# A two-layer transformer block on one core: routing and inversion a step sooner, comparison tables in bf16, and a sum of two products moved from VectorE to GpSimd

## The chip, the cores and the metric

The kernel runs on one core of a Trainium2 chip. The metric is the device time of one execution in microseconds (us); lower is better. A core has five engines with a program each: TensorE (PE, with its weight loads PEld), VectorE (DVE), ScalarE (ACT), GpSimd (POOL) and SyncE (SP, which only issues DMAs). They run side by side and wait for one another on semaphores; each executes its own instructions strictly in the order in which they are written.

## The reference, cut to what matters

The input is 4096 tokens of width 256. Layer 0 has a delta-rule attention and then two rounds of a mixture of experts; layer 1 has a linear attention and one round of another mixture with 8 experts. The change touches the mixtures. One round of layer 0 is

```python
for j in range(C):                                   # C = 2 rounds
    gate = xf @ router_W[j] + router_b[j]
    _, ids = top_k(gate + gate_bias[j], 2)           # 6 experts, two are picked per token
    weights = softmax over the two picked gates
    h = xf @ exp_Wup[e] + exp_bup[e]                 # for each expert e
    h = silu(h @ exp_Wg[e] + exp_bg[e]) * h
    combined = sum of weights * (h @ exp_Wdown[e] + exp_bdown[e])
    s = (xf @ share_Wup + share_bup).reshape(-1, 2, 256)   # two shared units, all tokens
    s = silu(s @ share_Wg + share_bg) * s
    share_out = (s @ share_Wdown + share_bdown).sum(axis=1)
    xf = rmsnorm(xf + combined + share_out) * norm_w[j]
```

Both shared units have the same `share_Wdown`, so their gated products can be summed before that multiplication.

## The kernel before

The stages follow one another: attention of layer 0 (`a_...`), the two rounds of the first mixture (`b_...`, called round 0 and round 1), the attention of layer 1 (`m_...`), and the second mixture (`d_...`, with `dispatch_...` for its routing).

A round is a row of 37 steps, j = 0 to 36, of 512 tokens each: 8 "new" steps (first shared unit, tile 0 to 7), 8 "old" steps (j = 8 to 15: second shared unit, the same tiles read back from DRAM), and 21 "sort" steps (j = 16 to 36: the blocks of tokens sorted by expert). A step turns its 512 rows (8 transposes), multiplies by the gate and up matrices in three fp32r passes each (12 matmuls of 512 columns each), forms the gated product, and multiplies by the down matrix. New steps have no down multiplication: they leave their gated product in `shared`. An old step forms its own product in `gs`, adds `shared` to it (L1390 to L1393, the semaphore is `joined`), rounds it into a high part on ACT (`m_hi`, `rounded_product`) and a low part on DVE (`m_lo`, L1396), and PE multiplies both by the down matrix.

All engines walk the same list, software-pipelined by hand. In turn j (`turn_steps`), `now` is step j, `after` is step j + 1 and `third` is step j + 2; PE does gate(after), turn(third), up(after), down(now). DVE and ACT do their share of the same three steps in a written order.

Routing is threaded into the old steps by three constants (L66). `routing_vector` picks the two experts of every token on DVE (some 30 small dependent operations) with two exponentials on ACT in between, at the end of turn `ROUTE_AT` = 7. In turn `COUNT_AT` = 8 PE counts the tokens per expert (`counts`), and DVE computes ranks and slots (`ranks_vector`, `places_vector`). The slot table is then inverted, so that each slot knows its token: in four quarters DVE compares slot numbers with a row of consecutive numbers and writes one-hot tables in bf16 (`hot_vector`: `b_hot_at`, L1519, 16 x 84 elements; `b_hot_in`, L1520, 16 x 128), POOL multiplies the first by the tile number (`hot`, L1557) and ACT by the partition number (`hot_part`, L1234), and PE multiplies the tables (`inverse`, L1147) at the end of turns `INVERT_AT` = 9 to 12. `index_vector` then makes the lists of rows.

POOL issues the 84 indirect gathers (`gathers`, L1567, four per block into `got`) and the 84 indirect scatters (`scatters`, L1574, from `sent` to DRAM) of a round. The first gathers wait for the lists (`gather_at`) and for the transposes of the last old step, which free the buffers of `got`. Blocks are gathered six ahead (`AHEAD`). A scatter waits for the block's result (`o`), and DVE's next write to the same of two `sent` buffers waits for the scatter to land.

The second mixture has the same routing (`dispatch_vector`, L2119 and L2120) but does it with nothing else beside it.

Of the kernel before, what the change touches and what calls it, by code (L numbers as in the profile page):

```python
# [14 lines left out]
P = 128  # L15
N, D = 4096, 256
KD = D // P
NT = N // P
TB = 512
NB = N // TB  # L20
# [15 lines left out]
AHEAD = 6  # L36
# [26 lines left out]
NQB, NQD = NBB * QB, NBD * QB  # L63
STEPS, LB, WM = 2 * NB + NBB, 2 + NBB, KD * D
OUTS = STEPS - NB
ROUTE_AT, COUNT_AT, INVERT_AT = NB - 1, NB, NB + 1  # L66
COLS = PICKS * NT
DISP = {}
_n = 0
# [94 lines left out]
def mid(vec, n):  # L164

    return vec.unsqueeze(1).broadcast_to([P, n, vec.shape[1]])


def spread(cols, w):

    return cols.unsqueeze(2).broadcast_to([P, cols.shape[1], w])
# [1139 lines left out]
def b_vector(v, b, s, link, r, rnd):  # L1311
# [70 lines left out]
    def gated(st):  # L1382
        for o in range(KD):
            v.wait_ge(r.sg.sem, r.sg.at(st.i, o + 1))
            v.wait_ge(r.up_ps.sem, r.up_ps.at(st.i, o + 1))
            gs = product_of(b, st)[:, o, :]
            v.scalar_tensor_tensor(gs, B[o][:, :], b_bias(b, st, 0, o), gs, ALU.add, ALU.mult).then_inc(r.m.sem, 1)  # L1387
        if st.out is None:
            return
        if st.kind == "old":  # L1390
            for o in range(KD):
                v.wait_ge(r.m.sem, r.m.at(st.i, o + 1))
                v.tensor_tensor(b.gs[:, o, :], b.gs[:, o, :], b.shared[:, st.n % NB, o, :], ALU.add).then_inc(r.joined.sem, 1)  # L1393
        for o in range(KD):
            v.wait_ge(r.m_hi.sem, r.m_hi.at(st.out, o + 1))
            v.tensor_tensor(b.m_lo[st.par][:, o, :], b.gs[:, o, :], f32(b.m_hi[st.par][:, o, :]), ALU.subtract).then_inc(r.m_lo.sem, 1)  # L1396
# [118 lines left out]
def hot_vector(v, b, r, rnd, j):  # L1515
    cs = slice(j * COLS // 4, (j + 1) * COLS // 4)
    if j:
        v.wait_ge(r.inverse.sem, r.inverse.at(4 * rnd + j - 1))
    v.tensor_tensor(b.hot_at[:, :, :], mid(b.disp[:, DISP["iotaq"]][:, 0:NQB], COLS // 4), spread(b.at_f[:, cs], NQB), ALU.is_equal).then_inc(r.hot_at.sem, 1)  # L1519
    v.tensor_tensor(b.hot_in[:, :, :], mid(b.disp[:, DISP["iota"]], COLS // 4), spread(b.in_f[:, cs], P), ALU.is_equal).then_inc(r.hot_in.sem, 1)  # L1520


def inverted_vector(v, b, link, r, rnd, j):
# [21 lines left out]
def b_gpsimd(g, b, s, r, dram, rnd):  # L1545
# [8 lines left out]
    def hot(j):  # L1554
        cs = slice(j * COLS // 4, (j + 1) * COLS // 4)
        g.wait_ge(r.hot_at.sem, r.hot_at.at(4 * rnd + j))
        g.tensor_tensor(b.hot_id[:, :, 0, :], b.hot_at[:, :, :], spread(b.disp[:, DISP["turn"]][:, cs], NQB), ALU.mult).then_inc(r.hot_turn.sem, 1)  # L1557

    def gathers(k):
        kg = rnd * NBB + k  # L1560
        if k >= 4:
            g.wait_ge(r.gT_ps.sem, r.gT_ps.at(first_sort(kg - 4)))
        else:
            g.wait_ge(r.gT_ps.sem, r.gT_ps.at(rnd * STEPS + 2 * NB - 1))
        for c in range(QB):
            q = k * QB + c
            g.indirect_dma_start(b.got[:, kg % 4, c, :], None, dram.rows[rnd], bass.IndirectOffsetOnAxis(b.gather_i[:, q:q + 1], 0)).then_inc(r.gathered[kg % 4].sem, 16)  # L1567
# [8 lines left out]
    for t in range(NB):  # L1576
        if rnd == 0:
            rs(t)
        else:
            rms_gpsimd(g, b, r, 0, t)  # L1580
    for j in range(4):
        hot(j)
    g.wait_ge(r.gather_at.sem, r.gather_at.at(rnd))
    for k in range(AHEAD):
        gathers(k)
    g.wait_ge(r.scatter_at.sem, r.scatter_at.at(rnd))
    for k in range(NBB):
# [481 lines left out]
def dispatch_vector(v, b, s, link, r, E, nblk):  # L2069
# [46 lines left out]
    v.wait_ge(r.xh.sem, r.xh.at(NB - 1))  # L2116
    for j in range(4):
        cs = slice(j * COLS // 4, (j + 1) * COLS // 4)
        v.tensor_tensor(b.hot_at[:, cs, :], mid(table("iotaq")[:, 0:nq], COLS // 4), spread(b.at_f[:, cs], nq), ALU.is_equal).then_inc(r.hot_at.sem, 1)  # L2119
        v.tensor_tensor(b.hot_in[:, cs, :], mid(table("iota"), COLS // 4), spread(b.in_f[:, cs], P), ALU.is_equal).then_inc(r.hot_in.sem, 1)  # L2120
    v.wait_ge(r.inverse.sem, r.inverse.at(0))
    v.tensor_copy(b.found, b.bank[2][:, 0:2 * nq]).then_inc(link.sem, 1)
    v.wait_ge(link.sem, link.next())
# [274 lines left out]
def program(nc, d, out):  # L2398
    ctx = ExitStack()
    with ctx:  # L2400
# [3 lines left out]
        def sb(scope, name, shape, dt=F32):  # L2404
            return scope.enter_context(nc.sbuf_tensor(name, shape, dt))[(slice(None),) * len(shape)]
# [80 lines left out]
        b.router = {kind: sb(after_a, "router_" + kind, [P, KD, E1 if kind == "D" else E0]) for kind in ("B0", "B1", "D")}  # L2486
        b.disp = sb(after_a, "disp", [P, NDISP])
        b.before, b.every = sb(after_a, "before", [P, P], BF16), sb(after_a, "every", [P, P], BF16)
        b.logits, b.r_z, b.r_t, b.r_one, b.r_two = (sb(after_a, n, [P, NT, EP]) for n in ("logits", "r_z", "r_t", "r_one", "r_two"))
        b.r_top, b.r_ga, b.r_gb = (sb(after_a, "r_" + n, [P, NT]) for n in ("top", "ga", "gb"))  # L2490
        b.p_stats, b.p_mv = ([sb(after_a, f"p_{n}{i}", [P, CT, w]) for i in range(2)] for n, w in (("stats", 6), ("mv", 2)))
# [2 lines left out]
        def dispatch_buffers(scope, name, E, nblk):  # L2494
# [6 lines left out]
            b.n_blocks, b.first_block, b.last_block = (sb(scope, n + what, [P, E]) for what in ("n_blocks", "first_block", "last_block"))  # L2501
            b.past, b.expert_f = sb(scope, n + "past", [P, nblk, E]), sb(scope, n + "expert_f", [P, nblk])
            b.where = sb(scope, n + "where", [P, E, NT])
            b.slot_f, b.in_f, b.at_f = (sb(scope, n + what, [P, COLS]) for what in ("slot_f", "in_f", "at_f"))
            b.slot_i, b.in_i, b.at_i = (sb(scope, n + what, [P, COLS], I32) for what in ("slot_i", "in_i", "at_i"))
            b.found, b.source, b.padding = (sb(scope, n + what, [P, w]) for what, w in (("found", 2 * nq), ("source", nq), ("padding", nq)))

# [138 lines left out]
        def vector_b(v, link):  # L2646
# [4 lines left out]
            v.tensor_copy(b.before, b.disp[:, DISP["before"]]).then_inc(link.sem, 1)  # L2651
            v.wait_ge(link.sem, link.next())
            v.tensor_copy(b.every, b.ones[:, :]).then_inc(link.sem, 1)
            v.wait_ge(link.sem, link.next())
            v.tensor_scalar(bB.junk[:, 0, :], bB.junk[:, 0, :], float(NS), None, ALU.mult).then_inc(link.sem, 1)
            v.wait_ge(link.sem, link.next())
# [240 lines left out]
```

## Time and profile before

| what | us |
|---|---|
| median of 3 runs (2326.99 to 2327.37) | 2327.17 |
| the profiled execution, its own time | 2324.75 |
| its span, first to last instruction | 2323.0 |

| engine | busy us | share of the span |
|---|---|---|
| PE | 1851.0 | 80% |
| PEld | 1596.7 | 69% |
| DVE | 1448.5 | 62% |
| POOL | 1048.0 | 45% |
| ACT | 981.7 | 42% |

The profile records each instruction with its start, its duration and the source line; "L1557" is line 1557 of the kernel before. The span is 1.75 us short of the profiled execution's own time. The shares are means over stages of different kinds: round 0 lies at about 700 to 1118 us, round 1 at 1120 to 1553, the second mixture's routing at 1922 to 1970.

### The profile page before, as it was taken

What the parts mean: (1) busy time and instruction counts of PE and PEld (TensorE: products, weight loads), DVE (VectorE), ACT (ScalarE), POOL (GpSimd) and SP (SyncE); (2) the same over time, 40 slices, a digit from 0 to 9 for tenths busy, and PEclk for the clock granted to TensorE, in tenths of its full rate; (3) what the DMA queues carried; (4) which work ended last, traced back from release to release, by engine and by line L of the source; (5) the groups of instructions that cost most, each with busy time, mean ns of one, the idle gap of its engine ahead of it and who ended that gap; (6) DMA issues with size and microseconds to landing.
All of it is one profiled execution on the core that took longest, in us unless ns stands there. A gap on an engine that the chain in (4) does not pass through costs nothing.

```text
span 2323.0 us, 30851 instructions
## 1 busy us (share of the span) xinstructions
PE 1851.0 (80%) x10946; PEld 1596.7 (69%) x10946; DVE 1448.5 (62%) x2506; ACT 981.7 (42%) x1882; POOL 1048.0 (45%) x1108
## 2 busy tenths in 40 slices
PE   3799999999987979999387999955777352899990
PEld 2788888888876768887366888753555352799990
DVE  3555446544426687776467777656886687566556
ACT  4244333433222334555353355435655121566652
POOL 0122223222211026777210377753666693777735
PEclk7999999999996989999688999987888655899995
DMA  5000000000031214666333066654000012566726
GB/s 190 1 1 10 9 9 9 0 9 9 10 128 59 91 44 114 194 197 189 116 118 107 21 197 202 180 174 130 28 0 1 9 56 73 160 189 191 183 92 227
DMA packets 140367, 216.45 MB, mean 93 GB/s; under 512 B 25682, under 2 KB 98644, under 8 KB 137300
## 3 DMA queue, kind: packets, MB, share of 16 engines
q1 hardware_dynamic: 115284, 146.68, 19.6%
q0 software_dynamic: 24960, 68.19, 10.5%
q8 instruction: 69, 1.13, 0.2%
q14 instruction: 54, 0.44, 0.1%
HBM read 157.12 MB, written 57.16 MB: 92 GB/s over the span
## 4 chain that ended last, share of the span: by engine, by line
PE 42%; POOL 19%; issue 16%; DVE 12%; ACT 7%; DMA 3%; SPq 0%; POOLq 0%; DVEq 0%; ACTq 0%
PE bank L144 24%; POOL got L1567 6%; POOL b_kept L1574 5%; PE bank L1851 5%; PE bank L390 2%; DMA got<-b_kept 2%; PE bank L401 1%; PE bank L398 1%; POOL a_aTm L795 1%; POOL pd_gh L2008 1%; PE bank L2235 1%; DVE d_back L2383 1%; PE bank L1088 1%; PE bank L1097 1%; DVE x L2387 1%
## 5 line engine op out<-in xcount | busy, mean ns | idle before, releaser
L155 POOL TENSOR_TENSOR spare_g<-neg_half 128x1 f32<-128x1 f32 x96 | 28.2, 294 | 612.7 <-ACT a_sg L492 153.6
L144 PE MATMUL bank<-gT_hi,w_hi 128*128 128x512 f32 x592 | 253.0, 427 | 3.2 <-DVE gT_lo L1380 3.2
L144 PE MATMUL bank<-gT_lo,w_hi 128*128 128x512 f32 x592 | 242.7, 410 | 0.0
L144 PE MATMUL bank<-gT_hi,w_lo 128*128 128x512 f32 x592 | 242.3, 409 | 0.0
L1574 POOL DMA_INDIRECT b_kept<-sent,b_scatter_i x168 | 174.2, 1037 | 61.0 <-issue 49.7
L1567 POOL DMA_INDIRECT got<-b_rows,b_gather_i x168 | 169.4, 1008 | 70.8 <-issue 50.0
L1380 DVE TENSOR_TENSOR gT_lo<-bank,gT_hi 128x512 fp32r<-128x512 f32 x148 | 96.4, 686 | 125.6 <-ACT gT_hi L1205 79.5
L1230 ACT ACTIVATE m_hi<-gs 128x512 fp32r<-128x512 f32 x116 | 73.0, 633 | 176.5 <-DVE gs L1387 108.0
L144 PE MATMUL bank<-w_hi,m_hi 128*128 128x256 f32 x464 | 131.3, 283 | 11.6 <-DVE sent L1409 11.6
L144 PEld LDWEIGHTS bank<-gT_hi,w_lo 128*128 128x128 f32 x592 | 116.6, 197 | 29.2
L144 PEld LDWEIGHTS bank<-gT_hi,w_hi 128*128 128x128 f32 x592 | 117.9, 199 | 25.8 <-DVE gT_lo L1380 3.3
L2209 POOL DMA_INDIRECT d_kept<-d_sent,d_scatter_i x92 | 103.8, 1129 | 67.0 <-DVE d_sent L2351 45.7
L144 PEld LDWEIGHTS bank<-gT_lo,w_hi 128*128 128x128 f32 x592 | 117.8, 199 | 22.4
L144 PE MATMUL bank<-w_hi,m_lo 128*128 128x256 f32 x464 | 130.9, 282 | 0.0
L144 PE MATMUL bank<-w_lo,m_hi 128*128 128x256 f32 x464 | 130.6, 282 | 0.0
L795 POOL TENSOR_TENSOR a_aTm<-a_aT,masks 128x512 f32<-128x512 f32 x56 | 71.1, 1280 | 118.1 <-PE bank L390 93.3
L2204 POOL DMA_INDIRECT d_got<-d_rows,d_gather_i x92 | 101.7, 1106 | 32.5 <-issue 27.7
L2344 DVE TENSOR_TENSOR d_m_lo<-bank,d_m_hi 128x512 fp32r<-128x512 f32 x92 | 61.5, 689 | 78.8 <-ACT d_m_hi L2299 78.8
L1557 POOL TENSOR_TENSOR b_hot_id<-b_hot_at,disp 128x1344 bf16<-128x1344 bf16 x8 | 35.4, 4420 | 161.5 <-DVE b_hot_at L1519 161.5
L144 PE MATMUL bank<-v_hi,d_m_hi 128*128 128x256 f32 x368 | 106.0, 288 | 0.9 <-DVE d_sent L2351 0.9
L144 PE MATMUL bank<-v_lo,d_m_hi 128*128 128x256 f32 x368 | 104.2, 283 | 0.0
L144 PE MATMUL bank<-v_hi,d_m_lo 128*128 128x256 f32 x368 | 104.2, 283 | 0.0
(436 smaller groups left out, 5770.6 us busy)
## 6 DMA issues: line engine op xcount, KB each, us to landing
w_raw<-in_units SPq DMA_DIRECT2D x92, 256.0 KB, 3.3
v_raw<-in_units SPq DMA_DIRECT2D x23, 1024.0 KB, 5.0
w_raw<-b_folded SPq DMA_DIRECT2D x44, 256.0 KB, 3.6
b_rows<-x SPq DMA_DIRECT2D x16, 512.0 KB, 3.0
got<-b_rows SPq DMA_DIRECT2D x16, 512.0 KB, 3.9
got<-b_kept SPq DMA_DIRECT2D x16, 512.0 KB, 5.5
close_back<-b_kept SPq DMA_DIRECT2D x16, 512.0 KB, 8.7
d_back<-d_kept SPq DMA_DIRECT2D x16, 512.0 KB, 5.2
```

The lines of the kernel that those rows point to most:

```text
L144: ins = pe.matmul(out, a, b, start=first and n == 0, stop=last and n == of - 1)
L390: ins = pe.matmul(B[1][:, chunk(c)], b.aTm[l % 2][:, chunk(c)], b.xx[:, chunk(c)], start=True, stop=True)
L795: g.tensor_tensor(four(b.aTm[l % 2][:, :]), four(b.aT[:, :]), mid(b.maskT[:, l, :], CT), ALU.mult).then_inc((s.aTm if l else s.aTm0).sem, 1)
L1230: act.activation(b.m_hi[st.par][:, o, :], b.gs[:, o, :], ACT.Copy).then_inc(r.m_hi.sem, 1)
L1380: v.tensor_tensor(b.gT_lo[st.par][:, f, :], B[6 + f][:, :], f32(b.gT_hi[st.par][:, f, :]), ALU.subtract).then_inc(r.gT_lo.sem, 1)
L1557: g.tensor_tensor(b.hot_id[:, :, 0, :], b.hot_at[:, :, :], spread(b.disp[:, DISP["turn"]][:, cs], NQB), ALU.mult).then_inc(r.hot_turn.sem, 1)
L1567: g.indirect_dma_start(b.got[:, kg % 4, c, :], None, dram.rows[rnd], bass.IndirectOffsetOnAxis(b.gather_i[:, q:q + 1], 0)).then_inc(r.gath ...
L1574: g.indirect_dma_start(dram.kept[rnd], bass.IndirectOffsetOnAxis(b.scatter_i[:, q:q + 1], 0), b.sent[kg % 2][:, c, :], None).then_inc(r.sc ...
L1851: ins = pe.matmul(out, a, w, start=n == 0, stop=last and n == len(lhs) - 1)
L2204: g.indirect_dma_start(b.got[par][:, c, :], None, rows, bass.IndirectOffsetOnAxis(b.gather_i[:, k * QB + c:k * QB + c + 1], 0)).then_inc(r ...
L2209: g.indirect_dma_start(kept, bass.IndirectOffsetOnAxis(b.scatter_i[:, k * QB + c:k * QB + c + 1], 0), b.sent[k % 2][:, c, :], None).then_i ...
L2344: v.tensor_tensor(b.m_lo[k % 2][:, o, :], B[o][:, :], f32(b.m_hi[k % 2][:, o, :]), ALU.subtract).then_inc(r.m_lo.sem, 1)
```

## The change

Five edits. The three constants go down by one, so routing, count and inversion come one turn sooner. The row of consecutive numbers (`iota`, `iotaq`) and the two slot tables that are compared with it (`in_f`, `at_f`) become bf16, in both mixtures; two casts make the former once. The addition of `shared` leaves DVE's `gated` and becomes `join` on POOL. POOL's list is written turn by turn: `join(after)` for every old step, `hot` in turns 7 to 10, and the first 16 gathers ahead of the last `join`. The remaining gathers and scatters follow as before.

```diff
-ROUTE_AT, COUNT_AT, INVERT_AT = NB - 1, NB, NB + 1
+ROUTE_AT, COUNT_AT, INVERT_AT = NB - 2, NB - 1, NB
...
-        if st.kind == "old":
-            for o in range(KD):
-                v.wait_ge(r.m.sem, r.m.at(st.i, o + 1))
-                v.tensor_tensor(b.gs[:, o, :], b.gs[:, o, :], b.shared[:, st.n % NB, o, :], ALU.add).then_inc(r.joined.sem, 1)
...
-    v.tensor_tensor(b.hot_at[:, :, :], mid(b.disp[:, DISP["iotaq"]][:, 0:NQB], COLS // 4), spread(b.at_f[:, cs], NQB), ALU.is_equal).then_inc(r.hot_at.sem, 1)
-    v.tensor_tensor(b.hot_in[:, :, :], mid(b.disp[:, DISP["iota"]], COLS // 4), spread(b.in_f[:, cs], P), ALU.is_equal).then_inc(r.hot_in.sem, 1)
+    v.tensor_tensor(b.hot_at[:, :, :], mid(b.iotaq[:, 0:NQB], COLS // 4), spread(b.at_f[:, cs], NQB), ALU.is_equal).then_inc(r.hot_at.sem, 1)
+    v.tensor_tensor(b.hot_in[:, :, :], mid(b.iota, COLS // 4), spread(b.in_f[:, cs], P), ALU.is_equal).then_inc(r.hot_in.sem, 1)
...
+    def join(st):
+        for o in range(KD):
+            g.wait_ge(r.m.sem, r.m.at(st.i, o + 1))
+            g.tensor_tensor(b.gs[:, o, :], b.gs[:, o, :], b.shared[:, st.n % NB, o, :], ALU.add).then_inc(r.joined.sem, 1)
...
-    for j in range(4):
-        hot(j)
-    g.wait_ge(r.gather_at.sem, r.gather_at.at(rnd))
-    for k in range(AHEAD):
+    for j, now, after, third in turn_steps(rnd):
+        if third is not None and third.kind == "sort" and third.k == 0:
+            g.wait_ge(r.gather_at.sem, r.gather_at.at(rnd))
+            for k in range(4):
+                gathers(k)
+        if after is not None and after.kind == "old":
+            join(after)
+        if COUNT_AT <= j < COUNT_AT + 4:
+            hot(j - COUNT_AT)
+    for k in range(4, AHEAD):
         gathers(k)
...
+        b.iota, b.iotaq = sb(after_a, "iota", [P, P], BF16), sb(after_a, "iotaq", [P, NQD], BF16)
...
-            b.slot_f, b.in_f, b.at_f = (sb(scope, n + what, [P, COLS]) for what in ("slot_f", "in_f", "at_f"))
+            b.slot_f = sb(scope, n + "slot_f", [P, COLS])
+            b.in_f, b.at_f = (sb(scope, n + what, [P, COLS], BF16) for what in ("in_f", "at_f"))
...
+            v.tensor_copy(b.iota, b.disp[:, DISP["iota"]]).then_inc(link.sem, 1)
+            v.wait_ge(link.sem, link.next())
+            v.tensor_copy(b.iotaq, b.disp[:, DISP["iotaq"]][:, 0:NQD]).then_inc(link.sem, 1)
+            v.wait_ge(link.sem, link.next())
```

The same replacement of the comparison's operands stands in `dispatch_vector`. `spread` repeats one column along the innermost axis, `mid` repeats a whole row.

The order of POOL's instructions in round 0, from the last reciprocal root of the new steps to the first scatters. Before:

```order
L155 TENSOR_TENSOR spare_g<-neg_half 128x1
L1550 TENSOR_SCALAR p_rs<-p_mv 128x4
L1552 TENSOR_TENSOR p_rs<-p_rs,neg_half 128x4
L1557 TENSOR_TENSOR b_hot_id<-b_hot_at,disp 128x16x84 x4
L1567 DMA got<-b_rows,b_gather_i 128x256 x28
L1574 DMA b_kept<-sent,b_scatter_i 18944x256 x4
```

and in the changed kernel, from the fourth table product (the `x6` are the sums of steps 12, 13 and 14, the `x2` that of step 15):

```order
L1553 TENSOR_TENSOR b_hot_id<-b_hot_at,disp 128x16x84
L1558 TENSOR_TENSOR gs<-gs,shared 128x512 x6
L1568 DMA got<-b_rows,b_gather_i 128x256 x16
L1558 TENSOR_TENSOR gs<-gs,shared 128x512 x2
L1568 DMA got<-b_rows,b_gather_i 128x256 x12
L1575 DMA b_kept<-sent,b_scatter_i 18944x256 x4
```

Ahead of that piece, each of the four table products has one pair of sums in front of it. The first gather now stands behind the sum of step 14, and the sum of step 15 behind 16 gathers.

The order of DVE's instructions in round 0, from the gated product of the last new step (step 7) to the start of routing and behind it. Before:

```order
L1387 SCALAR_TENSOR_TENSOR shared<-bank,bias_cols,shared 128x512 x2
L1380 TENSOR_TENSOR gT_lo<-bank,gT_hi 128x512 x2
L1387 SCALAR_TENSOR_TENSOR gs<-bank,bias_cols,gs 128x512 x2
L1393 TENSOR_TENSOR gs<-gs,shared 128x512 x2
L1396 TENSOR_TENSOR m_lo<-gs,m_hi 128x512 x2
L1364 TENSOR_TENSOR w_lo<-w_raw,w_hi 128x512
L834 TENSOR_TENSOR r_z<-logits,rows 128x32x6
```

and in the changed kernel, from the same `shared` product on and with the three operations ahead of it:

```order
L1380 TENSOR_TENSOR gT_lo<-bank,gT_hi 128x512 x2
L1364 TENSOR_TENSOR w_lo<-w_raw,w_hi 128x512
L1387 SCALAR_TENSOR_TENSOR shared<-bank,bias_cols,shared 128x512 x2
L834 TENSOR_TENSOR r_z<-logits,rows 128x32x6
L844 TENSOR_REDUCE r_top<-r_z 128x32
L846 TENSOR_TENSOR r_t<-r_z,r_top 128x32x6
```

Routing now stands directly behind the last new step's product and in front of the whole first old step (step 8); the pair of sums (L1393) is no longer on DVE, and between `gs` and `m_lo` of an old step DVE has nothing to do but wait.

## Rows read from the trace of the kernel before

**Rows 1.** The page's chain that ended last, by engine.
```profile
PE 42%; POOL 19%; issue 16%; DVE 12%; ACT 7%; DMA 3%; SPq 0%; POOLq 0%; DVEq 0%; ACTq 0%
```

**Rows 2.** Window: length, busy us (count) of PE, PEld, DVE, ACT, POOL; round 0's sort stage.
```profile
889.00:1120.00 231.00, 214.91 (x1295) 187.32 (x1293) 160.26 (x251) 112.58 (x197) 171.91 (x168) 0.98 0.63 181
```

**Rows 3.** Timeline of POOL: start, us, instruction [idle before <- releaser]; round 0's sort stage.
```profile
889.58 1.22 POOL L1567 DMA_INDIRECT got<-b_rows,b_gather_i  x1 [10.13 <-PE bank L1088]
...
910.85 0.94 POOL L1567 DMA_INDIRECT got<-b_rows,b_gather_i  x1 [0.30 <-issue]
...
926.73 1.00 POOL L1574 DMA_INDIRECT b_kept<-sent,b_scatter_i  x1 [0.30 <-issue]
...
1106.67 0.97 POOL L1574 DMA_INDIRECT b_kept<-sent,b_scatter_i  x1 [3.57 <-DVE sent L1409]
```

**Rows 4.** Timeline of DVE, turns 13 and 14 of round 0: two plain old steps.
```profile
889.06 1.29 DVE L1380 TENSOR_TENSOR gT_lo<-bank,gT_hi 128x512 fp32r<-128x512 f32 x2 [2.76 <-ACT gT_hi L1205]
890.27 0.74 DVE L1387 SCALAR_TENSOR_TENSOR gs<-bank,bias_cols,gs 128x512 f32<-128x512 f32 x1
891.61 0.75 DVE L1387 SCALAR_TENSOR_TENSOR gs<-bank,bias_cols,gs 128x512 f32<-128x512 f32 x1 [0.60 <-PE bank L144]
...
898.85 1.29 DVE L1380 TENSOR_TENSOR gT_lo<-bank,gT_hi 128x512 fp32r<-128x512 f32 x2 [2.10 <-ACT gT_hi L1205]
```

**Rows 5.** Timeline of DVE, from step 7's product to the first tables of round 0.
```profile
802.30 1.49 DVE L1387 SCALAR_TENSOR_TENSOR shared<-bank,bias_cols,shared 128x512 f32<-128x512 f32 x2
...
813.37 0.35 DVE L834 TENSOR_TENSOR r_z<-logits,rows 128x192 f32<-128x192 f32 x1
...
836.45 1.56 DVE L1519 TENSOR_TENSOR b_hot_at<-disp,b_at_f 128x1344 bf16<-128x1344 f32 x1
837.93 2.29 DVE L1520 TENSOR_TENSOR b_hot_in<-disp,b_in_f 128x2048 bf16<-128x2048 f32 x1
```

**Rows 6.** Chain that ended last: start, us, what; end of turns 9 and 11, round 0.
```profile
846.04 2.40 PE bank L1147 x16
...
868.35 1.21 DVE gs L1393 x2
869.58 0.63 ACT m_hi L1230
870.22 1.31 ACT b_hot_id L1234
871.66 1.32 PE bank L1147 x16
```

**Rows 7.** The page: POOL's sum-like row of layer 0's attention (128x512, two inputs).
```profile
L795 POOL TENSOR_TENSOR a_aTm<-a_aT,masks 128x512 f32<-128x512 f32 x56 | 71.1, 1280 | 118.1 <-PE bank L390 93.3
```

**Rows 8.** Timeline of POOL and DVE, turn 11 of round 0.
```profile
863.00 4.42 POOL L1557 TENSOR_TENSOR b_hot_id<-b_hot_at,disp 128x1344 bf16<-128x1344 bf16 x1 [8.10 <-DVE b_hot_at L1519]
866.26 0.74 DVE L1387 SCALAR_TENSOR_TENSOR gs<-bank,bias_cols,gs 128x512 f32<-128x512 f32 x1
```

**Rows 9.** Round 1: its first table product in the chain, its first gather on POOL.
```profile
1279.09 2.40 PE bank L1147 x16
...
1322.75 1.09 POOL L1567 DMA_INDIRECT got<-b_rows,b_gather_i  x1 [10.05 <-PE bank L1088]
```

**Rows 10.** Timeline of the second mixture's routing: DVE's tables, POOL's product.
```profile
1940.82 1.69 DVE L2119 TENSOR_TENSOR d_hot_at<-disp,d_at_f 128x1472 bf16<-128x1472 f32 x1
...
1942.43 2.29 DVE L2120 TENSOR_TENSOR d_hot_in<-disp,d_in_f 128x2048 bf16<-128x2048 f32 x1
...
1942.59 4.63 POOL L2160 TENSOR_TENSOR d_hot_id<-d_hot_at,disp 128x1472 bf16<-128x1472 bf16 x1 [24.66 <-DVE d_hot_at L2119]
...
1944.63 4.13 DVE L2119 TENSOR_TENSOR d_hot_at<-disp,d_at_f 128x1472 bf16<-128x1472 f32 x1
```

**Rows 11.** Timeline of DVE: end of the setup's small operations, and the next one.
```profile
692.31 0.49 DVE L1601 SCALAR_TENSOR_TENSOR bias_all<-junk,row_sign 128x256 fp32r<-128x256 f32 x1
704.19 0.18 DVE L1063 COPY bias_cols<-cols 128x16 f32<-128x16 f32 x1 [11.39 <-PE bank L1048]
```

More of the change, by code:

```diff
@@ L2118, in dispatch_vector @@
         cs = slice(j * COLS // 4, (j + 1) * COLS // 4)
-        v.tensor_tensor(b.hot_at[:, cs, :], mid(table("iotaq")[:, 0:nq], COLS // 4), spread(b.at_f[:, cs], nq), ALU.is_equal).then_inc(r.hot_at.sem, 1)
-        v.tensor_tensor(b.hot_in[:, cs, :], mid(table("iota"), COLS // 4), spread(b.in_f[:, cs], P), ALU.is_equal).then_inc(r.hot_in.sem, 1)
+        v.tensor_tensor(b.hot_at[:, cs, :], mid(b.iotaq[:, 0:nq], COLS // 4), spread(b.at_f[:, cs], nq), ALU.is_equal).then_inc(r.hot_at.sem, 1)
+        v.tensor_tensor(b.hot_in[:, cs, :], mid(b.iota, COLS // 4), spread(b.in_f[:, cs], P), ALU.is_equal).then_inc(r.hot_in.sem, 1)
     v.wait_ge(r.inverse.sem, r.inverse.at(0))
```

## The prediction, on record before the changed kernel ran

> **What bounds the kernel now.** Read the chain of waits first [rows 1]: no engine holds it alone, PE has 42% and POOL 19%, so a stage has to be looked at by itself. In the sort stages POOL is the pace. It issues the 168 gathers and scatters of round 0 one behind the other from 889.58 us on, each released by nothing but the one before it (0.30 us of issue), and its longest wait for another engine, 3.57 us, comes only at 1106.67 [rows 3]. PE is busy 214.9 of the stage's 231 us [rows 2], so it is not far behind. What matters is therefore when the first gather starts. It waits for PE's transposes of the last old step: they release it [rows 3], not the lists.
>
> In the old steps two lengths have to be kept apart. A plain one is 9.8 us (898.85 - 889.06, [rows 4]), PE from end to end. One with a table product is 12.0 us, and its end goes through DVE's product, the two sums, `m_hi`, ACT's table and PE's product in a row [rows 6]. So the sums lie on the path there, and ACT's `m_hi` is what reads them.
>
> **The change, part by part.** All of it is counted against the profiled execution (2324.75 us, 2.4 below the median of the runs shown).
>
> *Routing one turn sooner.* Routing starts behind step 7's product (802.30 + 1.49 = 803.79) and no longer behind step 8's (813.37): 9.6 us sooner [rows 5]. The price is that the four table products come a turn earlier, so that one plain step of 9.8 us more lies behind them. That is **+0.2**: the move itself buys nothing, since the gathers are still tied to the last old transposes, and the lists were not what they waited for.
>
> *The sums on POOL.* The trace has no such sum on POOL; the nearest row is POOL's product of two 128x512 fp32 tiles, 1.28 us [rows 7]. DVE needs 1.21 for a pair [rows 6], the pair on POOL 2.5, but its first half can start under DVE's second product. Three places:
> - Step 8: the ranks stand behind its low parts on DVE. A DVE operation with two operands in SBUF waits for a running POOL one: the table that takes 1.69 us alone takes 4.13 beside POOL's product [rows 10]. So the first low part waits for the second sum: **+0.6**.
> - The first table product: POOL starts on it 0.1 us behind the table (836.45 + 1.56 [rows 5]; the lag is that of [rows 10]) and is on it for 4.42 [rows 8], until 842.5. Step 9's pair then ends at 845.1, `m_hi` (0.63) and ACT's table (1.31 [rows 6]) follow, and PE's first product starts at 847.2 where it started at 846.04 [rows 6]: **+1.1**.
> - The next three: POOL's product ends at 867.42, the first gated half is ready at 867.00 [rows 8]. The pair runs 867.5 to 870.0, where DVE ended at 869.56 (868.35 + 1.21 [rows 6]): +0.44 each, **+1.3**.
>
> So the last old transposes come 3.2 us later in a round.
>
> *The first gather behind the sum of step 14.* Step 14's halves are ready at 891.0 and 892.4 [rows 4]. The pair on POOL ends at 893.7, the gather starts 0.3 later at 894.0, where it started at 889.58 [rows 3]: **+4.4**. Nothing covers it, POOL being the pace from here.
>
> *The sum of step 15 behind 16 gathers.* POOL works 2.6 us more inside the row of DMAs: **+2.6**. Who waits: ACT's rounding of step 15, everything behind that on ACT, then DVE's low part and PE's down multiplication. The 16 gathers take 21.3 us (910.85 - 889.58 [rows 3]), so this sum starts at 889.6 + 3.2 + 4.4 + 21.3 + 0.3 = 918.8 and ends at 921.3. Its operands are there some 10 us sooner (a step's second half is ready 3.3 us behind its `gT_lo` starts, [rows 4]). With the low part and some 3 us of down multiplication PE is through near 926, where it was through near 914 (the next `gT_lo` at 908.6, and up and down multiplication behind it). PE's delay (some 11.5) and POOL's (10.2) are nearly equal, so POOL's scatters hardly wait for results, and neither engine hides the other.
>
> *bf16 tables.* No row shows a DVE operation with two bf16 inputs. Its cost lies between the rows as they are (1.56 and 2.29 us, [rows 5], 1.69 and 2.29, [rows 10]) and half of them. Half would give: in the second mixture, where a quarter is `d_hot_in`, the rest of POOL's product and `d_hot_at` in a row (6.3 us, [rows 10]), 3 x 1.9 + 1.9 = 7.6; in each round 1.9 before the first product and 0.3 at each of the next three, 2.8. Together 13.1. I take no gain. The one number of these rows that is compared is read again and again along a table's row, and the operation writes bf16 already at about one element per 1.1 ns (2.29 us for 2048, [rows 5]): the nearest row is the row itself. The Trainium skill, "Vector Engine (DVE) Microarchitecture Reference", section 5.1, speaks against this part of the change: a two-source operation on 2-byte operands in which one element is read again with a step of 0 was seen at one result per cycle, and by that the sum stays as it is. "VectorE: DVE Perf Modes", the section on the perf-mode tier table, gives `tensor_tensor` on bf16 in SBUF twice the fp32 rate; by that the sum would be 13.1 smaller. No run here shows which holds.
>
> *The two casts* cost nothing: DVE ends its setup at 692.8 and then idles 11.39 us for PE [rows 11]; two operations no longer than the 0.49 in front of that gap fit ten times over. Without that cover they would cost under 1 us. The 19.4 us of sums that leave DVE (16 pairs of 1.21, [rows 6]) free no path but those counted.
>
> **The sum.** 0.2 + 0.6 + 1.1 + 1.3 + 4.4 + 2.6 = 10.2 us a round. Round 1 has the same shape: from its first table product to its first gather 43.7 us, as against 43.5 in round 0 ([rows 9], [rows 3, 6]). Twice that is 20.4: 2345.2 for an execution like the profiled one, **2347.6** against the median of 2327.17.
>
> **Rivals.**
> 1. *The tables run at twice the rate*, everything else as above: 20.4 - 13.1 = +7.3, 2334.5. For it: all operands are 16 bits wide. Against it: the repeated element. Chance 0.09.
> 2. *The sort stage takes up the late gathers.* PE idles 16 us in it [rows 2], and POOL waits for results at its end [rows 3]; were the end set there, by results and not by POOL's start, the 7.0 us of the two gather terms would vanish, leaving 3.2 a round: +6.4, 2333.6. Against it: POOL has hardly a gap over 200 us, and PE is as late as POOL. Chance 0.04.
> 3. *Faster.* The place is the same, the sort stage's slack, in a kernel whose tables run at the double rate: from 3.7 of the 7.0 us taken up in each round, the 13.1 of the tables exceed what is left. With all of it taken up the sum is 6.4 - 13.1 = -6.7: 2320.5. What speaks against each half is said above. Chance 0.03.
> 4. *Dearer than forecast.* POOL's sums meet DVE's two-operand work more often than I counted, and PE, idle for longer at the first product (which took 2.40 us where a later one took 1.32, [rows 6]), runs more matmuls slowly: 13.5 a round, 2354. For it: the two rows. Against it: those waits fall where DVE itself waits. Chance 0.08, and it lies in the forecast's own range.
>
> **How the numbers follow.** The forecast with its rival 4 has 0.84, the remaining 0.16 lies in rivals 1 to 3. The range reaches from rival 1 (2335) to rival 4 (2355) and leaves out about 0.1 below and a little above. A measurement of this kernel tells 0.2% (4.7 us) from no change. Faster by that needs rival 3: 0.03, and 0.01 for what I do not see. Within 0.2% lie partial forms of rivals 2 and 3: 0.04. Slower: 0.92.
>
> **What would show it.** Right: `b_hot_at` and `b_hot_in` still near 1.56 and 2.29 us; POOL's sums near 1.28; the first gather 7 to 8 us later in its round than now, directly behind the sums of step 14; the sums of step 15 some 21 us behind that, with ACT and PE waiting for them; the second mixture's routing as long as now. Wrong: tables at about half their time (rival 1), or a sort stage that ends less than 4 us a round later though its first gather is late (rivals 2 and 3).

## The result, and the profile of the changed kernel

The change makes the kernel slower. The median is 2351.86 us (2348.73 to 2359.84, 7 runs) against 2327.08 for the kernel before in the same measurement (8 runs); the ratio is 1.0115, 95% interval 1.0101 to 1.0129, which is 24 to 30 us. The forecast of 2347.6 lies 4.3 us below the median, the range of 2335 to 2355 holds it. The 20.4 us that it adds lie below the interval, and rival 4, with 2354, comes nearer (2.1 us).

The profiled execution spans 2347.4 us, 24.4 more than that of before. The chain that ended last, by engine, has hardly moved (compare [rows 1]):

```profile
PE 40%; POOL 20%; issue 16%; DVE 12%; ACT 8%; DMA 4%; SPq 0%; POOLq 0%; DVEq 0%; ACTq 0%
```

So, as before, the stage tells more than the shares. The groups of instructions by line and form show what the new and changed operations took (columns: line, engine, operation, out<-in, shape, count | busy us, mean ns of one | idle before):

```profile
L1558 POOL TENSOR_TENSOR gs<-gs,shared 128x512 f32<-128x512 f32 x32 | 40.7, 1284 | 106.6 <-DVE gs L1387 106.1
L1553 POOL TENSOR_TENSOR b_hot_id<-b_hot_at,disp 128x1344 bf16<-128x1344 bf16 x8 | 35.4, 4420 | 53.5 <-DVE b_hot_at L1515 53.5
L1515 DVE TENSOR_TENSOR b_hot_at<-iotaq,b_at_f 128x1344 bf16<-128x1344 bf16 x8 | 12.5, 1558 | 0.4
L1516 DVE TENSOR_TENSOR b_hot_in<-iota,b_in_f 128x2048 bf16<-128x2048 bf16 x8 | 18.3, 2285 | 0.0
```

The sums take 1.284 us each on POOL, as the nearest row had said (1.280, [rows 7]). The tables read bf16 now and still take 1.56 and 2.285 us, as in [rows 5]. Then the timeline of POOL in round 0 (start, us, instruction, in brackets the idle time before it and its releaser):

```profile
828.52 4.41 POOL L1553 TENSOR_TENSOR b_hot_id<-b_hot_at,disp 128x1344 bf16<-128x1344 bf16 x1 [9.23 <-DVE b_hot_at L1515]
832.90 2.48 POOL L1558 TENSOR_TENSOR gs<-gs,shared 128x512 f32<-128x512 f32 x2
...
894.47 2.64 POOL L1558 TENSOR_TENSOR gs<-gs,shared 128x512 f32<-128x512 f32 x2 [7.18 <-DVE gs L1387]
897.29 1.46 POOL L1568 DMA_INDIRECT got<-b_rows,b_gather_i  x1 [0.18 <-issue]
...
916.76 0.95 POOL L1568 DMA_INDIRECT got<-b_rows,b_gather_i  x1 [0.31 <-issue]
917.73 2.53 POOL L1558 TENSOR_TENSOR gs<-gs,shared 128x512 f32<-128x512 f32 x2
...
933.39 0.94 POOL L1568 DMA_INDIRECT got<-b_rows,b_gather_i  x1 [2.72 <-PE bank L1088]
...
939.77 1.20 POOL L1575 DMA_INDIRECT b_kept<-sent,b_scatter_i  x1 [1.26 <-DVE sent L1405]
```

The first gather starts at 897.29 where it started at 889.58 [rows 3], directly behind the sums of step 14 and no longer released by PE's transposes. The sum of step 15 starts 20.4 us behind it. What is new against the forecast stands in the last two rows: POOL now waits for PE and for a result (2.72 and 1.26 us), and the first scatter comes 13.0 us later than before (926.73, [rows 3]). Those who wait for the sum of step 15 are, in turn, ACT, DVE and PE:

```profile
919.07 0.63 ACT L1230 ACTIVATE m_hi<-gs 128x512 fp32r<-128x512 f32 x1 [11.72 <-POOL gs L1558]
```

```profile
919.73 1.92 DVE L1392 TENSOR_TENSOR m_lo<-gs,m_hi 128x512 fp32r<-128x512 f32 x2 [9.03 <-ACT m_hi L1230]
921.57 1.28 DVE L1403 TENSOR_TENSOR x<-x,bank 128x512 f32<-128x512 f32 x2
```

```profile
904.36 1.83 PE L1088 MATMUL bank<-ident,got 128*128 128x128 f32 x8 [3.37 <-DMA got<-b_rows,b_gather_i]
...
922.99 0.55 PE L144 MATMUL bank<-w_hi,m_hi 128*128 128x256 f32 x1 [3.33 <-DVE x L1403]
923.34 0.41 PE L144 MATMUL bank<-w_lo,m_hi 128*128 128x256 f32 x1
923.55 0.41 PE L144 MATMUL bank<-w_hi,m_lo 128*128 128x256 f32 x1
...
931.61 1.03 PE L1088 MATMUL bank<-ident,got 128*128 128x128 f32 x8
```

PE idles for the late gather (3.37 us) and again behind the late sum (3.33): the row names DVE's addition `x` (L1403), which stands directly behind the low parts in DVE's list and reads the bank that PE writes next. From 922.99 on its matmuls of 256 columns start 0.21 us apart; its next transposes, the ones that POOL waits for, start at 931.61, 8.6 us later. In round 1 the same piece takes 6.2 us, with 0.12 between the matmuls:

```profile
1370.34 0.35 PE L144 MATMUL bank<-w_hi,m_hi 128*128 128x256 f32 x1 [3.41 <-DVE x L1403]
1370.54 0.28 PE L144 MATMUL bank<-w_lo,m_hi 128*128 128x256 f32 x1
1370.65 0.28 PE L144 MATMUL bank<-w_hi,m_lo 128*128 128x256 f32 x1
...
1376.52 1.03 PE L1088 MATMUL bank<-ident,got 128*128 128x128 f32 x8
```

The window rows give the reason (length, busy us and count of PE, PEld, DVE, ACT, POOL, granted clock, DMA share, GB/s); the first is round 0, the second round 1:

```profile
920.00:931.00 11.00, 8.01 (x38) 7.63 (x39) 10.28 (x16) 6.70 (x12) 8.38 (x9) 0.69 0.54 150
...
1368.00:1376.00 8.00, 5.66 (x38) 5.27 (x39) 7.83 (x14) 6.08 (x12) 6.17 (x7) 1.00 0.40 114
```

The granted clock was 0.69 there in round 0, a mean over a part at 1.2 GHz and a part at 2.4, and 1.00 in round 1. Before, it was 1.00 in both. (The experiments will show that round 0 is the usual case, and round 1 of this execution the exception.)

To compare rounds of different kernels, whose starts differ by what lies ahead of them, I count from the start of a round's first gated product on DVE (`shared`, L1387) to three events: its first gather, its first scatter and its last scatter. In the kernel before the first products start at 730.14 and 1157.52, the last scatters at 1115.59 and 1550.04; in the changed one:

```profile
730.53 1.40 DVE L1387 SCALAR_TENSOR_TENSOR shared<-bank,bias_cols,shared 128x512 f32<-128x512 f32 x2
...
1172.02 1.40 DVE L1387 SCALAR_TENSOR_TENSOR shared<-bank,bias_cols,shared 128x512 f32<-128x512 f32 x2
```

and the last scatters at 1130.25 and 1574.64. So round 0 is 399.72 - 385.45 = 14.3 us longer, round 1 402.62 - 392.52 = 10.1: the whole 24.4. The forecast was 10.2 in each. The table holds these differences to the kernel before, each kernel by one profiled execution (round 0 / round 1). The version that alters only the tables' operands (e4) shows +1.3 / +1.2, and the one that adds work only behind the rounds (e8) +17.5 / +12.1 where the change has +14.3 / +10.1, so one execution is good to some 1 to 3 us a round.

Part of that scatter lies in the new steps, ahead of routing and of the first sum. From the first product of round 0 to that of step 7 it is 72.16 us before (802.30 - 730.14) and 71.85 in the change, but 75.56 in e8. The last column therefore counts the last scatter from step 7's product. There e4 has +0.9 / 0.0, and e8 +14.1 / +12.0.

| kernel | first gather | first scatter | last scatter | last scatter, from step 7 |
|---|---|---|---|---|
| forecast for the change | +7.6 / +7.6 | about +10.2 | +10.2 / +10.2 | +10.2 / +10.2 |
| the change | +7.3 / +7.4 | +12.7 / +10.9 | +14.3 / +10.1 | +14.6 / +9.8 |
| sums back on DVE (e1) | -0.7 / -0.7 | -0.6 / -0.7 | +0.6 / -0.1 | +0.9 / +0.1 |
| 12 gathers ahead of the last sum (e2) | +7.3 / +7.2 | +9.5 / +9.8 | +10.4 / +9.5 | +10.8 / +9.5 |
| sums of 14 and 15 on DVE (e3) | +5.0 / +3.4 | +5.0 / +3.5 | +6.0 / +2.8 | +3.5 / +2.1 |
| only 14 and 15 on POOL (e5) | +3.6 / +4.1 | +9.0 / +9.9 | +12.1 / +9.8 | +12.4 / +9.5 |
| e1 with untied gathers (e6) | -10.3 / -13.0 | +1.1 / -1.0 | +3.1 / -1.1 | +0.6 / -1.6 |
| before with untied gathers (e7) | +0.1 / -2.8 | +1.7 / -0.7 | +2.1 / -1.8 | -0.9 / -1.7 |

### The profile page after: what moved, and what is told of

Read it like the earlier page. It is cut to its first block, busy times and chain, and to the rows that moved or that the text cites. A ratio compares the mean times of both kernels' runs of the same rounds, so it can differ in the third digit from the quotient of the medians.

```text
span 2347.4 us, 30853 instructions
## 1 busy us (share of the span) xinstructions
PE 1859.3 (79%) x10946; PEld 1602.0 (68%) x10946; DVE 1438.3 (61%) x2476; ACT 982.3 (42%) x1882; POOL 1089.1 (46%) x1140
## 4 chain that ended last, share of the span: by engine, by line
PE 40%; POOL 20%; issue 16%; DVE 12%; ACT 8%; DMA 4%; SPq 0%; POOLq 0%; DVEq 0%; ACTq 0%
PE bank L144 23%; POOL got L1568 6%; POOL b_kept L1575 5%; PE bank L1858 5%; PE bank L390 2%; DMA got<-b_kept 2%; POOL gs L1558 1%; PE bank L401 1%; PE bank L398 1%; POOL a_aTm L795 1%; POOL b_hot_id L1553 1%; POOL pd_gh L2015 1%; PE bank L2242 1%; DMA b_kept<-sent,b_scatter_i 1%; DVE d_back L2390 1%
## 5 line engine op out<-in xcount | busy, mean ns | idle before, releaser
L1392 DVE TENSOR_TENSOR m_lo<-gs,m_hi 128x512 fp32r<-128x512 f32 x116 | 87.1, 755 | 36.6 <-ACT m_hi L1230 33.2
L144 PEld LDWEIGHTS bank<-w_hi,m_hi 128*128 128x128 f32 x464 | 88.5, 191 | 24.7 <-issue 22.6
```

The source lines that it names most:

```text
L144: ins = pe.matmul(out, a, b, start=first and n == 0, stop=last and n == of - 1)
```

## The experiments

My theory, as they began: the sums on POOL are the whole loss, by the terms of the forecast; round 0's surplus of 4 us is PE's lateness behind the sum of step 15. The main rivals: the sooner routing or the tables have a cost or gain of their own that the sums hide; the surplus has nothing to do with the place of that sum.

### e1: all sums back on VectorE

```diff
+        if st.kind == "old":
+            for o in range(KD):
+                v.wait_ge(r.m.sem, r.m.at(st.i, o + 1))
+                v.tensor_tensor(b.gs[:, o, :], b.gs[:, o, :], b.shared[:, st.n % NB, o, :], ALU.add).then_inc(r.joined.sem, 1)
...
-        if after is not None and after.kind == "old":
-            join(after)
```

> The changed kernel with all sums of steps 8 to 15 back on VectorE; routing one turn sooner, bf16 tables and the place of the gathers in GpSimd's list stay. My theory: what costs is the sums on GpSimd alone, so this is the kernel before plus the 0.2 us a round that the moved routing costs: about 2327.5 us, within 0.2% of before, first gather of round 0 within 1 us of 889.6 us. Rival (the sooner routing itself costs, by VectorE's order in turn 7): 2330 to 2335 us. Rival (the sooner routing gains, and the sums hid it): 2318 to 2323 us.

Measured: 2327.6 us, ratio 1.0005 (0.9993 to 1.0016). With the sums the whole loss is gone; the sooner routing, the bf16 tables and the new place of the gathers in the list cost nothing and bring nothing that shows (-2 to +4 us by the interval). The row of the first gather says why the lists bought nothing:

```profile
888.29 1.22 POOL L1572 DMA_INDIRECT got<-b_rows,b_gather_i  x1 [20.00 <-PE bank L1088]
```

POOL has been idle for 20.0 us, where it was 10.13 [rows 3], and PE's transposes release it as before.

### e2: 12 gathers ahead of the sum of step 15

```diff
-            for k in range(4):
+            for k in range(3):
                 gathers(k)
...
-    for k in range(4, AHEAD):
+    for k in range(3, AHEAD):
```

> The changed kernel with 12 gathers instead of 16 ahead of the sum of step 15. My theory: in round 0 the surplus over the forecast (14.65 us instead of 10.2) comes from TensorE, which waits for the low parts of step 15 and is then late at a lower clock; four gathers fewer bring that sum 5 us sooner (about 912.5 instead of 917.7 us), TensorE's lateness falls below GpSimd's, and the first scatter of round 0 comes 3 to 5 us sooner: 2347 to 2349 us. Rival (GpSimd's own 10.2 us a round are all there is, and the rest is something else, as the code or the DMA order): the place of the sum does not matter, 2351 to 2353 us.

Measured: 2345.22 us, ratio 1.0072 (1.0048 to 1.0096): 6.6 us below the change, more than expected. The two medians are from different measurements, but the intervals of the ratios do not overlap. POOL and the window of PE in round 0:

```profile
912.57 2.55 POOL L1558 TENSOR_TENSOR gs<-gs,shared 128x512 f32<-128x512 f32 x2
...
936.30 1.00 POOL L1575 DMA_INDIRECT b_kept<-sent,b_scatter_i  x1 [0.30 <-issue]
```

```profile
907.00:922.00 15.00, 15.00 (x94) 13.30 (x93) 9.72 (x15) 5.72 (x11) 12.08 (x13) 0.98 0.54 136
```

The sum comes 5.2 us sooner, PE has no second gap and runs at 0.98, and POOL waits for no one until its first scatter. Both rounds together are now 10.4 + 9.5 = 19.9 us longer than before, against the forecast's 20.4. So round 0's surplus goes with the place of that sum and with PE's lateness behind it, and the rest is what was forecast, as closely as one execution tells; the timed runs have 11 to 22 us.

### e3 and e5: the sums taken apart

```diff
+        if st.kind == "old" and st.n % NB >= 6:
+            for o in range(KD):
+                v.wait_ge(r.m.sem, r.m.at(st.i, o + 1))
+                v.tensor_tensor(b.gs[:, o, :], b.gs[:, o, :], b.shared[:, st.n % NB, o, :], ALU.add).then_inc(r.joined.sem, 1)
...
-        if after is not None and after.kind == "old":
+        if after is not None and after.kind == "old" and after.n % NB < 6:
             join(after)
```

That is e3; e5 has the two conditions the other way round.

> The changed kernel with the sums of steps 14 and 15 back on VectorE, those of steps 8 to 13 on GpSimd. My theory: the two gather terms (4.4 + 2.6 us a round) and the lateness in round 0 go, the four small terms (0.2 + 0.6 + 1.1 + 1.3 = 3.2 us a round) stay: 2333.5 us, first gather of round 0 at 893 us. Rival (the sort stage's slack hides small delays, all the loss is in the last two steps): 2327 us. Rival (GpSimd's sums beside VectorE's work cost more everywhere): over 2338 us.

> The complement of the run before: only the sums of steps 14 and 15 on GpSimd, those of steps 8 to 13 on VectorE. My theory (the terms add up): 0.2 + 4.4 + 2.6 = 7.2 us a round and the 4 us of lateness in round 0, about 18 us over before: 2345 us. Rival (the terms share cover, and either part alone costs nearly the whole): 2349 to 2352 us. Rival (only the pile-up of all terms makes TensorE late): 2341 us.

Measured: e3 2334.44 us, ratio 1.0031 (1.0020 to 1.0042), so 5 to 10 us over before where 6.4 were expected; e5 2346.96 us, ratio 1.0077 (1.0060 to 1.0094), 14 to 22 us where 18 were. The two ratios add up to 1.0108, the whole change has 1.0115: the terms add, within intervals of 5 and 8 us. By the profiled executions the parts are dearer than the whole (27.5 us for 24.4 in the last column), mostly because e5 shows PE's lateness in both rounds. The four small terms are about a quarter of the loss, the rest is the two gather terms with PE's lateness. e3's first gather is tied to PE's transposes again:

```profile
895.25 1.22 POOL L1572 DMA_INDIRECT got<-b_rows,b_gather_i  x1 [5.67 <-PE bank L1088]
```

In e5 POOL waits for PE in both rounds (2.81 us at 929.21, 2.92 at 1376.20), although its sums start 4 us sooner than in the change.

Where the small terms of the change lie can be read from DVE's rows in round 0, first before, then in the change (the first table of before is in [rows 5]):

```profile
848.48 0.33 DVE L1527 COPY b_found<-bank 128x168 f32<-128x168 f32 x1 [1.96 <-PE bank L1147]
...
885.02 0.33 DVE L1530 TENSOR_TENSOR b_found<-b_found,bank 128x168 f32<-128x168 f32 x1 [0.89 <-PE bank L1147]
```

```profile
826.88 1.56 DVE L1515 TENSOR_TENSOR b_hot_at<-iotaq,b_at_f 128x1344 bf16<-128x1344 bf16 x1
...
839.93 0.33 DVE L1523 COPY b_found<-bank 128x168 f32<-128x168 f32 x1 [1.97 <-PE bank L1147]
...
878.54 0.33 DVE L1526 TENSOR_TENSOR b_found<-b_found,bank 128x168 f32<-128x168 f32 x1 [0.89 <-PE bank L1147]
```

### e4: the bf16 tables alone

```diff
-    v.tensor_tensor(b.hot_in[:, :, :], mid(b.disp[:, DISP["iota"]], COLS // 4), spread(b.in_f[:, cs], P), ALU.is_equal).then_inc(r.hot_in.sem, 1)
+    v.tensor_tensor(b.hot_in[:, :, :], mid(b.iota, COLS // 4), spread(b.in_f[:, cs], P), ALU.is_equal).then_inc(r.hot_in.sem, 1)
...
+            b.in_f, b.at_f = (sb(scope, n + what, [P, COLS], BF16) for what in ("in_f", "at_f"))
```

(and the same for `hot_at`, in both mixtures, with the two casts; this is on the kernel before)

> The kernel before with the bf16 tables (row of numbers, slot tables, two casts) and nothing else of the change. My theory: the tables keep 1.56 and 2.29 us and the casts lie in a gap: 2327 us, within 0.2% of before. Rival (tables at the double rate, and in the whole change something else ate it): 2314 us. Rival (casts or the rounding of the slot tables cost): 2328 to 2330 us.

Measured: 2328.06 us, ratio 1.0003 (0.9989 to 1.0016). The tables keep their time, and the casts (0.23 and 0.21 us) lie in the setup's row of casts.

### e8: two more comparisons without a repeated number

```diff
+    for twice in range(2):
+        v.tensor_tensor(b.hot_in[:, 0:COLS // 4, :], mid(b.iota, COLS // 4), mid(b.iota, COLS // 4), ALU.is_equal).then_inc(link.sem, 1)
+        v.wait_ge(link.sem, link.next())
     for j in range(4):
```

> The changed kernel with two more comparisons in the second mixture's routing, each of two plain bf16 rows of 128 numbers repeated 16 times (2048 elements, no single element repeated along the innermost axis), written into the table that is overwritten afterwards; they are additional work and change nothing that is computed. My theory (the repeated element holds the tables at 2.29 us): about 1.2 us each. Rival (writing or reading bf16 gives no double rate in this form at all): 2.29 us each. Third (the table operations run at the double rate already with fp32 inputs by way of the bf16 output): 1.2 us here would then be wrong too and 2.29 remain.

Measured: 2356.64 us (two executions), ratio 1.0125 (1.0105 to 1.0145); the durations are what counts here.

```profile
L2125 DVE TENSOR_TENSOR d_hot_in<-iota 128x2048 bf16<-128x2048 bf16 x2 | 2.4, 1224 | 0.1
L2130 DVE TENSOR_TENSOR d_hot_in<-iota,d_in_f 128x2048 bf16<-128x2048 bf16 x4 | 9.1, 2280 | 0.0
```

Same engine, operation, size, types and output: 1.224 us with two plain rows, 2.280 where one operand is one number read again along the row. So a bf16 comparison can run at nearly twice the rate, and with one repeated number it did not. (Both operands were the same row here; e9 has two different ones.)

Ahead of the second mixture e8 is the change itself, and so a second execution of its rounds. On POOL:

```profile
938.04 0.95 POOL L1568 DMA_INDIRECT got<-b_rows,b_gather_i  x1 [2.67 <-PE bank L1088]
...
1384.82 0.95 POOL L1568 DMA_INDIRECT got<-b_rows,b_gather_i  x1 [3.00 <-PE bank L1088]
```

Here POOL waits for PE in both rounds. From the down multiplication to the next transposes PE takes 8.6 and 8.9 us, as in round 0 of the change (8.6). With e5 (8.7 and 8.8) that makes five of the six rounds that have 16 gathers ahead of the last sum; only round 1 of the change's profiled execution (6.2) does without. So the surplus is not a matter of round 0. With it in both rounds, as in e8, the last column gives 14.1 + 12.0 = 26.1 us, which lies within the 24 to 30 us of the timed runs.

### e6 and e7: the first gathers untied from the last old transposes

A block's gathers need only their own one of four `got` buffers. e6 is e1, e7 is the kernel before, each with

```diff
-            g.wait_ge(r.gT_ps.sem, r.gT_ps.at(rnd * STEPS + 2 * NB - 1))
+            g.wait_ge(r.gT_ps.sem, r.gT_ps.at(rnd * STEPS + 2 * NB - 4 + kg % 4))
```

> All sums on VectorE, routing one turn sooner, and each of the first gathers waits only for the transposes that free its own buffer (before: for those of the last old step). My theory: the sooner routing buys nothing by itself because the first gather is tied to the last old transposes; untied, the lists of round 0 are ready near 876 us and the first 12 gathers can run ahead of 889.6 us. GpSimd is then some 12 us ahead, and TensorE (215 of the stage's 231 us busy) becomes the bound: 4 to 8 us a round gained, 2311 to 2319 us. Rival (TensorE or the DMAs already hold the stage): 2325 to 2328 us. Rival (gathers beside the old steps' own DMAs slow these): over 2328 us.

> The kernel before with the same untied gathers and routing where it was. My theory: lists ready near 886.2 us, so at most 3.3 us a round: 2321 to 2324 us; the difference to the run before is what routing one turn sooner is worth once the gathers are untied. Rival (the lists never bound anything, the buffers alone did): as the run before, 2311 to 2319 us. Rival: no change, 2327 us.

Measured: e6 2322.93 us, ratio 0.9982 (0.9972 to 0.9992); e7 2325.63 us, 0.9997 (0.9987 to 1.0006). The gain of e6 is there, but 4 us and not the 4 to 8 a round that I expected; e7 is its rival "no change". The two intervals overlap, so that routing one turn sooner is worth something once the gathers are untied is not shown. Round 0 of e6 on POOL:

```profile
902.48 0.95 POOL L1572 DMA_INDIRECT got<-b_rows,b_gather_i  x1 [1.10 <-PE bank L1088]
...
912.27 0.95 POOL L1572 DMA_INDIRECT got<-b_rows,b_gather_i  x1 [4.99 <-PE bank L1088]
...
922.54 0.95 POOL L1572 DMA_INDIRECT got<-b_rows,b_gather_i  x1 [5.41 <-PE bank L1088]
...
928.92 1.20 POOL L1579 DMA_INDIRECT b_kept<-sent,b_scatter_i  x1 [1.26 <-DVE sent L1409]
```

The first gather comes 10 us sooner, and ahead of the fifth to seventh block POOL waits all of it away (1.10 + 4.99 + 5.41), for PE, which frees one buffer in some 10 us. My expectation had spread PE's 16 us of slack [rows 2] over the stage. Cut in two, the window of the kernel before shows where they lie:

```profile
889.00:1059.00 170.00, 168.94 (x1020) 147.75 (x1018) 125.34 (x196) 90.85 (x160) 130.66 (x128) 1.00 0.65 188
1059.00:1120.00 61.00, 45.97 (x278) 39.57 (x276) 34.92 (x55) 21.74 (x39) 41.25 (x40) 0.94 0.56 161
```

For 170 us PE is as full as POOL, whose 130.66 us of work come with 0.30 us of issue ahead of each of its 128 DMAs. A POOL that starts later delays the end, as the change shows; a POOL that starts sooner helps little. The profiled execution of e6 is not one that shows its gain (its rounds are +3.1 and -1.1, and +0.6 and -1.6 from step 7), so where the 4 us come from stays open.

### e9 and e10: slot numbers in pairs

e8 suggests a cure: write every slot number twice, side by side, and read pairs. The tables stay the same.

```diff
+    v.tensor_copy(b.in_f, spread(b.in_i, 2)).then_inc(link.sem, 1)
...
+    v.tensor_tensor(by2(b.hot_in[:, :, :]), mid2(b.iota, COLS // 4), spread2(b.in_f[:, cs, :], P), ALU.is_equal).then_inc(r.hot_in.sem, 1)
```

with `in_f` now 128 x 64 x 2, `by2` and `mid2` cutting a row of 128 into 64 pairs, and `spread2` repeating a pair 64 times. e9 is e4 with this, e10 is e6 with this.

> The kernel before with the bf16 tables, and every slot number written twice side by side, so that the comparison reads pairs of neighbouring numbers along a table's row and no longer one number again and again; the tables themselves are the same. The extra comparisons of two plain bf16 rows took 1.22 us where the tables take 2.28. My theory: a pair of neighbours is enough, b_hot_in falls from 2.28 to about 1.2 us and b_hot_at from 1.56 to about 0.85; what that is worth is then the price set on my rival 1, up to 13.1 us: about 2314 to 2318 us. Rival (a pair of neighbours, read again and again, is no better than one number): 2.28 us as before and 2326 to 2328 us. Second rival (the tables are faster, but the path in the second mixture runs through GpSimd's product and the rounds hide the rest): 2320 to 2325 us.

> Sums on VectorE, routing one turn sooner, gathers tied to their own buffers (the version at 0.9982 of before), and the slot numbers in pairs. My theory: the gains of that version (4 us) and of the pairs add up, 2310 to 2316 us. Rival (TensorE holds the sort stage, so what the pairs save in the rounds is lost and only the second mixture gains): 2316 to 2320 us. Rival (pairs are no faster): 2322 to 2323 us.

Measured: e9 2317.98 us, ratio 0.9962 (0.9948 to 0.9975); e10 2314.41 us, 0.9945 (0.9932 to 0.9959). Both beat the kernel before, and e10 is the best version of this study, 12 us below it. The tables of e9, first in round 0, then in the second mixture (the rows to hold against [rows 10]):

```profile
837.99 0.86 DVE L1534 TENSOR_TENSOR b_hot_at<-iotaq,b_at_f 128x1344 bf16<-128x1344 bf16 x1
838.77 1.22 DVE L1535 TENSOR_TENSOR b_hot_in<-iota,b_in_f 128x2048 bf16<-128x2048 bf16 x1
...
1943.05 0.93 DVE L2134 TENSOR_TENSOR d_hot_at<-iotaq,d_at_f 128x1472 bf16<-128x1472 bf16 x1
1943.89 1.22 DVE L2135 TENSOR_TENSOR d_hot_in<-iota,d_in_f 128x2048 bf16<-128x2048 bf16 x1
1945.03 3.37 DVE L2134 TENSOR_TENSOR d_hot_at<-iotaq,d_at_f 128x1472 bf16<-128x1472 bf16 x1
```

```profile
1944.06 3.56 POOL L2175 TENSOR_TENSOR d_hot_id<-d_hot_at,disp 128x1472 bf16<-128x1472 bf16 x1 [23.96 <-DVE d_hot_at L2134]
1948.48 3.56 POOL L2175 TENSOR_TENSOR d_hot_id<-d_hot_at,disp 128x1472 bf16<-128x1472 bf16 x1 [0.86 <-DVE d_hot_at L2134]
```

A quarter takes 1948.48 - 1944.06 = 4.4 us, where it took 6.3 [rows 10]. From the first table to the last step of the gather lists (`d_gather_i`) it is 1964.60 - 1943.05 = 21.6 us, before 1969.69 - 1940.82 = 28.9: 7.3 us gained. That is most of e9's gain (6 to 12 us by the interval); in the rounds little is left. In e10's chain that ended last some of POOL's share has gone to PE, compare [rows 1]:

```profile
PE 49%; issue 14%; POOL 13%; DVE 12%; ACT 8%; DMA 3%; SPq 0%; POOLq 0%; DVEq 0%; ACTq 0%
```

## Why the prediction was right, step by step

- *Routing one turn sooner buys nothing*: right. e1 is at 1.0005, and its POOL just idles 10 us longer for the same transposes.
- *The sums' price, 1.28 us on POOL*: 1.284 measured.
- *The four small terms, 3.2 us a round*: e3 has 5 to 10 us for both rounds against 6.4, right within its interval. No experiment takes the four apart, but the rows of round 0 do, and the right sum is partly luck. The +0.6 of step 8 came to nothing: from the start of routing to the first table it is 23.09 us (826.88 - 803.79), before 23.08 (836.45 - 813.37). The low parts do end 0.7 us later, but behind them stands a `w_lo` of 0.68 us where an `x` of 1.28 us stood. The first table product took +1.0 for +1.1 (839.93 - 826.88 = 13.05, before 848.48 - 836.45 = 12.03), the next three +2.1 for +1.3 (878.54 - 839.93 = 38.61, before 885.02 - 848.48 = 36.54).
- *The first gather behind the sum of step 14*: with the 3.2 ahead of it +7.6 forecast, +7.3 and +7.4 measured, on the row and for the reason named.
- *The sum of step 15 behind 16 gathers*: this is the term that was mis-sized. POOL's 2.6 us are right (2.53). But "PE's delay (some 11.5) and POOL's (10.2) are nearly equal, so POOL's scatters hardly wait for results" held in round 1 alone (one wait of 1.26 us). It took PE at the high clock. In round 0 PE was through with step 15's down multiplication at 928.8 and not near 926, 2.4 us of it lost at the low clock; POOL then waited 2.72 and 1.26 us, one wait of 1.23 us for `sent` was added near the round's end, and the round ended 4.1 us later than forecast. e2, which differs by four gathers, has neither of the first two waits and no second gap on PE, and lands on the forecast's sum (19.9 for 20.4). e5 and e8 wait for PE in both rounds, so the term is too small by some 2 us in each, and the forecast was as near to the profiled execution as it was because that execution's round 1 escaped, which is luck.
- *The tables at no gain* (rival 1 at 0.09): right, and for the reason given, as e4 and e8 show. The Trainium skill, "Vector Engine (DVE) Microarchitecture Reference", section 5.1, which I weighed against the trace, holds here: one result per cycle with the repeated element (2.28 us), twice that without (1.22). The Trainium skill, "VectorE: DVE Perf Modes", section "Rules for kernel authors", asks for dense operands with a step of 1 for the double rate, which a single repeated number is not.
- *The price of rival 1, 13.1 us*: too high. The second mixture's part was 7.6, and 7.3 are measured. The rounds' part was 2.8 each; e9 as a whole gains about 8.8, so some 1.5 are left for both rounds. In e9 the first table product does come 1.8 us sooner (837.99 to 848.25 as against 836.45 to 848.48), and the next quarter gives 1.1 of it back (13.6 from copy to sum, before 12.5).
- *Rival 2, a sort stage that absorbs*: wrong for a late start, as forecast. The way from e1 to e6 shows the other side of the same thing: PE is as full as POOL for most of the stage.
- *Rival 4, dearer than forecast (13.5 us a round, 0.08)*: it came true in part. The median of the change lies 24.8 us above before, nearer to the rival's 27 than to 20.4. Round 0 has 14.3 us, and PE did run matmuls at the low clock; but the place is behind the sum of step 15, and not the first table product, which cost what the forecast said.

## What to carry to other kernels

An operation that moves to an engine which paces the next stage is paid at full price there, and again by everyone who waits for it; where it stands in that engine's list can matter as much as what it takes (four gathers more or fewer ahead of 2.5 us of sums a round: 6.6 us between the medians). Where two engines paced a stage together, a late start of one was paid in full, and a head start of 10 us gained little. Before counting on a faster type, look at how each operand steps along its innermost axis; where one number is repeated, a pair of copies cost next to nothing (23.11 us from routing to the first table in e9, 23.08 before) and gave back part of what the type alone did not.

## What the runs showed of the hardware that was not expected

- A pair of neighbouring bf16 numbers, read again 64 times along a row, is enough for the double rate: 1.22 us for 2048 elements where a single repeated number takes 2.28, and 0.86 for 1344 where it takes 1.56.
- POOL's table product got faster though nothing of its own changed: 4.63 to 3.56 us in the second mixture, 4.42 to 3.35 in the rounds. The 1.07 us are what DVE's `hot_in` beside it lost (2.28 to 1.22). And `d_hot_at` takes 2.44 us longer beside the product than alone in both (4.13 - 1.69, 3.37 - 0.93). So the two run one after the other, and a POOL row of 4.42 us holds only 2.13 of its own work. The forecast had seen DVE wait for POOL, not POOL for DVE. The Trainium skill, "SBUF — State Buffer", section "SBUF: two separate sides", calls it an exclusive lock that an instruction holds to its end; the rows agree.
- Behind the first gap PE ran at 1.2 GHz for a while in both rounds of the change (granted clock 0.57 from 904 to 908, 0.61 from 1352 to 1356). Behind the second it did so in round 0 (3.33 us of gap, 0.55 from 923 to 929) and not in round 1 (3.41 us, 1.00 from 1371 to 1377). In e5 and e8 it did in all four rounds (gaps of 3.2 to 3.4 us, 0.54 to 0.58 over some 6 us behind them). What decides the runs do not show.
